# Far messages of a four-layer graph kernel: preparation placed ahead of the choice of path, three-row corrections from bfloat16 parts, sums turned under the last unit, and row algebra on pairs of columns

## The chip, the cores and the metric

One core of one Trainium2 chip runs the whole program. The metric is the device time of that core in microseconds. Engines are TensorE (PE; its weight loads are PEld), VectorE (DVE), ScalarE (ACT), GpSimd (POOL) and SyncE (SP), which issues most transfers. They share only semaphores: each engine runs its own list of instructions in order.

## The reference, cut to what matters

Four graph layers over 2048 nodes with 128 features, each followed by `x = layernorm(x + layer(x, adj))`. The change lies in layer 1, a hyperbolic attention:

```python
x_tan = _logmap0(x, c)
x_loc = _logmap(x[:, None, :], x[None, :, :], c)
left = x_tan @ att_w[:d]
right = x_tan @ att_w[d:]
att = sigmoid(left[:, None] + right[None, :] + att_b) * adj
support_t = einsum('ij,ijd->id', att, x_loc)
return _proj(_expmap(x, support_t, c), c)
```

The logarithmic map between two nodes, summed over all neighbours j of a node i, is a message; its weight depends on the distance of the two nodes, on the sigmoid and on the adjacency. After layernorm the rows are long (squared norm 128), so a short form holds ("far"), in which the weight is a cubic in a scaled distance. The exponential map and the projection afterwards need only a few scalars for each node: x.x, x.t, t.t and the sum s1 of the weights.

## The kernel before, in words

Nodes are in T = 16 tiles of 128; NB = 4 banks hold 4 tiles (512 columns) each. PSUM is split in two halves of 2048 columns, ACC and WRK. The features XC have nodes on partitions. S holds one column block of 16 floats (one per tile) for each named scalar (`c_("alpha")` and so on). `link` makes each step of an engine wait for the step before it. `raises(name)` and `reached(name)` count up one semaphore for each engine, or for each engine and path, in the order written in STEPS, so a list of instructions on an engine is a fixed order by hand. SBUF beyond the adjacency is one arena; `at(kib, cols)` names a place in it, and places are used again and again.

Stage one, up to line 1529: adjacency transposed, layer 0, normalisation in four banks (`normalise(0, n, LS)`), and for each bank the eight dot products with the attention vector (`attention_products`, scratch in G4). VectorE then waits for late weights (s_w1, s_w3; the first is loaded after the last bank), makes x2, pn, m1, ScalarE makes the norm and two logarithms for an artanh (L1128 to L1133), and VectorE makes the logits lc and rc and counts the nodes for which the far form holds. TensorE sums the count over partitions (L695), VectorE compares and writes PATH. Then every engine loads PATH into a register (`general_path`, L349) and branches.

The far path (L756 on TensorE, L1191 on ScalarE, L1602 on VectorE) begins with preparation:
- VectorE: alpha = 1/m1; XM = XC * alpha; diagonal matrices DGA and DGE of alpha and of exp(-left); small columns.
- TensorE: transposes of XM into ACC (L561); rows of alpha and of exp(-left) over all partitions as products of ones with the diagonals (`wide`, L567).
- ScalarE: XTh, the bfloat16 part of XM transposed; XA and CA, operands of 65 rows that carry corrections to the distances in rows 0, 32 and 64; ELR.
- VectorE: XTl, then the low parts of a row of XA and of CA (one partition, 2048 columns each), then XMD, the features of the message product.

Then come H * T = 32 units of 128 source nodes by U = 1024 target nodes. In unit u TensorE makes the distances (L777, six matmuls, and L781, two with the corrections), the adjacency in float32 (L792) and the message sums of the unit before (L803); ScalarE makes the sigmoid (a logarithm and an exponential) and a square; VectorE has three passes of 1024 columns. After 16 units the sums of the first half are copied to FT.

Behind the loop ScalarE copies the second half to FT, TensorE turns 16 tiles (L556, by CENTRE, which takes the mean off) and sums the weights (L821), VectorE scales the turned sums to TN and takes 16 dots with XC, ScalarE squares 16 tiles. The paths join. VectorE goes through a chain of steps on 16 columns (L1657 to L1712) to two factors, ca and cb, for each node, with two visits to ScalarE, and then makes the new features bank by bank. When VectorE has raised tangent_ready, GpSimd starts to lay down constants for the sort of layer 2 (L452 to L472); one of these is a memset of SW, 128x2048 bfloat16 (L466).

Of the kernel before, what the change touches and what calls it, by code (L numbers as in the profile page):

```python
# [7 lines left out]
BF16 = mybir.dt.bfloat16  # L8
# [6 lines left out]
P = 128  # L15
# [8 lines left out]
BANK = 512  # L24
# [10 lines left out]
COLS = ["rs", "lnr", "d", "sq", "rs2", "d2", "mean", "var", "lnv", "rstd", "x2", "pn", "ipn", "la", "lb",  # L35
# [9 lines left out]
    "tensor": ["norms_T", "index_lanes_T", "far_total", "wgT", "logit_weights", "xw", "column_logits_T",  # L45
# [3 lines left out]
        "degree1", "index_lanes_T_copied", "norm", "artanh_logs", "wgT_copied", "logit_weights_copied", "w_norm", "w_exp", "r_inverse_norm",  # L49
# [5 lines left out]
        "norm2", "norm_clipped", "far_counted", "path_chosen", "tangent_ready",  # L55
# [12 lines left out]
    "far_tensor": ["scaled_T", "alpha_rows", "left_rows", "far_sums_back", "far_weight_sums"],  # L68
    "far_scalar": ["left_right", "scaled_T_high", "alpha_high", "source_row", "source_row_high",
        "left_rows_copied", "far_sums0", "far_sums1", "far_tangent_squared"],  # L70
    "far_vector": ["scaled", "far_diagonal", "left_diagonal", "far_biases", "scaled_T_low", "alpha_low",
        "source_row_low", "message_features", "far_tangent"],
# [3 lines left out]
def gnn_stack_program(nc, x, adj, w1, b1, w2, b2, att_w, att_b, wg, a_vec, w_self, w_neigh, out):  # L76
# [6 lines left out]
    with ExitStack() as ctx:  # L83
# [40 lines left out]
        AUGS, AUGB = KQ[:, 3:4], KQ[:, 4:5]  # L124
# [31 lines left out]
        AUG = 65  # L156
# [4 lines left out]
        BLOCK_PICK, PICK_DRAFT = NORMS[:, 64:64 + T // 2].bitcast(BF16), NORMS[:, 96:96 + T]  # L161
# [34 lines left out]

        XMD = tiles(at(8, N))
# [3 lines left out]
        XM, DGA, DGE, CF = tiles(at(32, N)), tiles(at(40, N)), tiles(at(48, N)), at(56, N)  # L201
        fV = [at(32, U), at(36, U), at(48, U)]
        fM = [at(40, U), at(44, U), at(56, U)]
        IDB, CENTRE = at(52, P, BF16), at(53, P)
# [106 lines left out]

        def bc(n):
            return c_(n).unsqueeze(2).to_broadcast([P, T, D])
# [86 lines left out]
        def _(pool):  # L400
# [10 lines left out]
            for v in range(3):  # L411
                link(nc.gpsimd.affine_select(out=PICK_DRAFT, in_=PICK_DRAFT, compare_op=ALU.not_equal, fill=1.0,
                                             base=-T * v, pattern=[[-1, T]], channel_multiplier=1))
            nc.gpsimd.tensor_copy(BLOCK_PICK, PICK_DRAFT).then_inc(raises("selector"), 1)
# [28 lines left out]
            with pool.If(general):  # L443
                for u in range(H * T):
# [66 lines left out]
        def _(pe):  # L511
# [181 lines left out]

            pe.wait_ge(*reached("far_counted"))
            nc.tensor.matmul(WRK[:, 0:1], ones[:, :], c_("far")[:, 0:1], start=True, stop=True).then_inc(raises("far_total"), 1)  # L695
            with pe.If(general_path(pe)):
                pe.wait_ge(*normalised(0))
# [58 lines left out]
            with pe.Else():  # L756
                pe.wait_ge(*reached("scaled"))
                transposes(ACC, lambda t: XM[:, t, :]).then_inc(raises("scaled_T"), 1)
                pe.wait_ge(*reached("far_diagonal"))
                wide(WRK, ones[:, :], flat(DGA), N).then_inc(raises("alpha_rows"), 1)  # L760
                pe.wait_ge(*reached("left_diagonal"))
                pe.wait_ge(*reached("scaled_T_low"))
                wide(ACC, ones[:, :], flat(DGE), N).then_inc(raises("left_rows"), 1)
                pe.wait_ge(*reached("alpha_low"))
                pe.wait_ge(*reached("source_row_low"))

                def distance(u):
# [28 lines left out]
                def far_messages(u):  # L796
# [7 lines left out]
                    ins.then_inc(s_fmm, 1)  # L804
# [5 lines left out]
                for u in range(H * T):  # L810
# [9 lines left out]
                for t in range(T):  # L820
                    ins = nc.tensor.matmul(WRK[:, t:t + 1], FT[:, t * P:(t + 1) * P], ones[:, 0:1], start=True, stop=True)  # L821
                ins.then_inc(raises("far_weight_sums"), 1)
# [195 lines left out]
        def _(act):  # L1018
# [26 lines left out]
            def tangent_squares():  # L1045
                for t in range(T):
# [86 lines left out]
            f(c_("lb"), c_("pn"), ACT.Ln, bias=1.0, scale=-1.0).then_inc(raises("artanh_logs"), 1)  # L1133
            with act.If(general_path(act)):
# [56 lines left out]
            with act.Else():  # L1191
                far_link = linker(act, s_fact)
                far_link(f(c_("e1"), c_("lc"), ACT.Exp, scale=-1.0))
# [810 lines left out]
```

## Time and profile before

| | before |
|---|---|
| runs, median (lowest to highest) | 857.56 us (857.54 to 860.94) |
| profiled execution, its own time | 857.99 us |
| its span, first to last instruction | 856.2 us |
| mean granted clock of TensorE | 0.904 |
| PE / DVE / ACT / POOL busy | 699.1 / 588.8 / 407.5 / 209.0 us |
| chain that ended last | PE 44%, DVE 24%, issue 17%, ACT 7%, POOL 6% |

Busy times say little here, since no engine is busy throughout: the chain of waits runs through all of them. A clock of 1.00 is 2.4 GHz, 0.50 is 1.2 GHz. Rows of a timeline or of the chain begin with the start and the length in us. "issue" in the chain is time in which an engine waited for nothing that the profile shows. An instruction of a helper carries the helper's line: L1022 is every ScalarE activation, L1363, L1366 and L1369 VectorE's `tt`, `ts` and `stt`.

### The profile page before, as it was taken

The page shows a single profiled execution, that of the slowest core. Times are in us where ns is not written, and L with a number is a line of the kernel's source. Part 1 is how long each engine was busy: PE and PEld are TensorE (multiplying, and loading weights), DVE is VectorE, ACT ScalarE, POOL GpSimd, SP SyncE. Part 2 cuts the span into 40 slices and gives each one's busy share as a digit, 9 for nine tenths or more (in the row PEclk, how much of TensorE's full clock was granted, in tenths as well). Part 3 has the DMA queues.
Part 4 walks back from the last instruction along what each step waited for, and adds up shares of the span by engine and source line. Part 5 has one row for each costly group of instructions (what it writes and reads, how often), then busy time and mean ns, then how long its engine had stood idle before and what let it go on. Part 6 is the DMA issues. An engine that isn't in the chain of part 4 may idle for free.

```text
span 856.2 us, 10404 instructions
## 1 busy us (share of the span) xinstructions
PE 699.1 (82%) x3690; PEld 365.9 (43%) x3690; DVE 588.8 (69%) x989; ACT 407.5 (48%) x664; POOL 209.0 (24%) x198
## 2 busy tenths in 40 slices
PE   4788989995993469999994283795989999899895
PEld 3555544442452224444444263342334444344463
DVE  3664059999497668888885867897788778811414
ACT  3776130001214177767763466735677677501314
POOL 3664007776000000000002012764234323200000
PEclk9999999996997589999998565797899999999999
DMA  8862961211000000000000013980000000496001
GB/s 307 297 246 97 421 274 47 56 53 43 1 1 8 3 1 0 1 0 1 1 0 1 1 50 105 419 349 12 0 1 1 1 1 0 168 422 246 1 1 49
DMA packets 20695, 78.90 MB, mean 92 GB/s; under 512 B 2976, under 2 KB 10144, under 8 KB 12448
## 3 DMA queue, kind: packets, MB, share of 16 engines
q1 hardware_dynamic: 15776, 56.17, 17.2%
q0 software_dynamic: 4864, 22.03, 7.0%
q8 instruction: 31, 0.51, 0.3%
q14 instruction: 24, 0.20, 0.1%
HBM read 58.26 MB, written 19.92 MB: 91 GB/s over the span
## 4 chain that ended last, share of the span: by engine, by line
PE 44%; DVE 24%; issue 17%; ACT 7%; POOL 6%; DMA 1%; POOLq 0%; DVEq 0%; SPq 0%; ACTq 0%
PE PS L515 12%; DVE arena L1363 8%; PE PS L803 6%; POOL arena L507 6%; ACT arena L1022 5%; PE PS L577 5%; PE PS L777 4%; PE PS L638 4%; PE PS L598 3%; PE PS L792 3%; DVE arena L1433 2%; DVE arena L1432 2%; DVE arena L1366 2%; DVE arena L1378 1%; PE PS L781 1%
## 5 line engine op out<-in xcount | busy, mean ns | idle before, releaser
L1022 ACT ACTIVATE arena<-PS 128x1024 f32<-128x1024 f32 (+6 forms) x85 | 75.6, 894 | 189.0 <-PE PS L515 52.4
L1022 ACT ACTIVATE arena<-arena 128x128 f32<-128x128 f32 (+16 forms) x129 | 108.7, 844 | 104.2 <-DVE arena L1366 85.8
L515 PE MATMUL PS<-AT,arena 128*128 128x512 bf16 x576 | 130.3, 384 | 11.7 <-DVE arena L1363 11.7
L1022 ACT ACTIVATE arena<-arena,S 128x128 f32<-128x128 f32 (+1 forms) x116 | 84.2, 726 | 30.9 <-DVE S L1366 22.1
L963 PE MATMUL PS<-AT,arena 128*128 x372 | 89.2, 391 | 0.0
L515 PEld LDWEIGHTS PS<-AT,arena 128*128 128x128 bf16 x576 | 55.8, 99 | 76.9 <-issue 13.8
L437 POOL DMA_INDIRECT arena<-in_x_dram,arena x64 | 61.3, 958 | 64.0 <-DVE arena L1433 44.8
L1369 DVE SCALAR_TENSOR_TENSOR arena<-arena 128x1024 f32<-128x1024 f32 (+3 forms) x51 | 61.0, 1196 | 16.6 <-ACT arena L1022 16.1
L1363 DVE TENSOR_TENSOR arena<-PS,arena 128x1024 f32<-128x1024 f32 (+7 forms) x55 | 60.2, 1104 | 11.8 <-PE PS L792 7.3
L1363 DVE TENSOR_TENSOR AT<-PS,AT 128x512 bf16<-128x512 f32 x64 | 40.5, 685 | 34.0 <-ACT AT L1022 33.8
L598 PE MATMUL PS<-ident,arena 128*128 128x128 f32 x256 | 42.4, 313 | 24.6 <-DVE AT L1363 14.3
L638 PE MATMUL PS<-arena 128*128 128x512 f32 x128 | 60.9, 620 | 1.1 <-DVE arena L1433 1.0
L803 PE MATMUL PS<-arena 128*128 128x512 f32 x128 | 60.3, 592 | 1.0 <-DVE arena L1369 1.0
L963 PEld LDWEIGHTS PS<-AT,arena 128*128 x372 | 37.3, 100 | 47.2 <-issue 9.0
L978 PE MATMUL PS<-arena 128*128 128x512 bf16 x192 | 48.1, 388 | 6.8 <-DVE arena L1363 6.5
L777 PE MATMUL PS<-arena 128*128 128x512 bf16 x192 | 48.1, 387 | 5.1 <-DVE arena L1363 4.6
L507 POOL CAST arena<-XC 128x1024 bf16<-128x1024 f32 x22 | 33.5, 1524 | 68.0 <-DVE XC L1369 68.0
L1022 ACT ACTIVATE arena<-PS,S 128x1024 f32<-128x1024 f32 x32 | 35.6, 1113 | 29.0 <-PE PS L781 29.0
L598 PEld LDWEIGHTS PS<-ident,arena 128*128 128x128 f32 x256 | 34.5, 161 | 34.4 <-issue 25.9
L1363 DVE TENSOR_TENSOR arena<-arena 128x1024 bf16<-128x1024 f32 (+10 forms) x46 | 43.7, 960 | 6.5 <-POOL arena L507 5.6
L577 PE MATMUL PS<-AT,arena 128*128 128x512 bf16 x192 | 46.0, 383 | 1.8 <-DVE AT L1363 1.8
L428 POOL TENSOR_TENSOR arena<-arena 128x1024 f32<-128x1024 f32 x16 | 37.6, 2353 | 30.7 <-DVE arena L1405 16.3
(233 smaller groups left out, 1097.1 us busy)
## 6 DMA issues: line engine op xcount, KB each, us to landing
arena<-in_adj_dram SPq DMA_DIRECT2D x16, 1024.0 KB, 6.7
adjacency_transposed<-AT SPq DMA_DIRECT2D x16, 1024.0 KB, 14.8
AT<-adjacency_transposed SPq DMA_DIRECT2D x16, 1024.0 KB, 20.9
arena<-in_x_dram,arena POOLq DMA_INDIRECT x64, 2.5
features<-XC SPq DMA_DIRECT2D x1, 1024.0 KB, 5.1
weighted_features<-arena SPq DMA_DIRECT2D x1, 1024.0 KB, 5.2
out_dram<-XC SPq DMA_DIRECT2D x4, 256.0 KB, 2.3
AT<-adjacency_transposed,arena POOLq DMA_INDIRECT x16, 13.7
```

Source lines behind the costliest of these rows:

```text
L437: nc.gpsimd.indirect_dma_start(out=G4[:, t, m, :], out_offset=None, in_=x, in_offset=bass.IndirectOffsetOnAxis(ap=IDX[:, t, m:m + 1], axis ...
L507: nc.gpsimd.tensor_copy(gH[v % 3], gZ[v % 3]).then_inc(s_gh, 1)
L515: return nc.tensor.matmul(ACC[:, bank(n)], lhs[:, k, :], src[:, k, bank(n)], start=first, stop=k == T - 1 and lhs is XSl and not closing, ...
L577: ins = nc.tensor.matmul(ACC[:, bank(n)], lhs[:, k, :], src_[:, k, bank(n)], start=k == 0 and lhs is X0h and src_ is ATh, stop=k == T - 1 ...
L598: ins = nc.tensor.transpose(WRK[:, k * P:(k + 1) * P], stage[:, t % STAGES, k * P:(k + 1) * P], ident[:, :])
L638: nc.tensor.matmul(dst[:, bank(n)], ZT[:, t * P:(t + 1) * P], ZT[:, bank(n)], start=True, stop=False, skip_group_check=True)
L777: nc.tensor.matmul(dst[:, n * BANK:(n + 1) * BANK], lhs[:, jj], rhs[:, g], start=lhs is XTh and rhs is XTh, stop=False)
L803: ins = nc.tensor.matmul(ACC[:, c], XMD[:, j, :], fM[u % 3][:, c], start=j == 0, stop=j == T - 1)
L963: nc.tensor.matmul(dst[:, n * BANK:(n + 1) * BANK], lhs[:, j:j + T, :][:, bass.ds(k, 1), :].rearrange("p o f -> p (o f)"), AT[:, bass.ds(k ...
L1022: return nc.scalar.activation(out_, in_, func, **kw)
L1363: return nc.vector.tensor_tensor(o, a, b, op)
L1369: return nc.vector.scalar_tensor_tensor(out=o, in0=a, scalar=s, in1=b, op0=op0, op1=op1)
```

## The change

It does four things. First, all preparation of the far loop moves ahead of the branch on every engine, woven into the computation of the choice; the general path, not taken here, waits for it. Second, the correction operands XA and CA have three rows instead of 65: alpha, the source term and exp(-left) are each split by VectorE into bfloat16 parts on 16 columns, turned by one matmul, and spread to rows by 16 small matmuls with a one-hot selector (ROW_PICK, BLOCK_PICK), with no diagonals and no one-partition subtraction. GpSimd makes the second selector at its start. Third, the turning of the first half of the message sums goes under the last unit, and the second half goes on in two banks. Fourth, the columns of S are set in another order, so that steps work on two neighbouring columns at once (`pair`, `both`), and some steps that need no sums go ahead of the branch.

TensorE ahead of the branch:

```diff
+            pe.wait_ge(*reached("alpha_parts"))
+            parts_turned(WRK[0:3 * T, 0:P], ALPHA_PARTS)
+            parts_turned(WRK[0:3 * T, P:2 * P], SOURCE_PARTS).then_inc(raises("alpha_parts_T"), 1)
+            pe.wait_ge(*reached("alpha_parts_T_copied"))
+            rows_spread(WRK, ALPHA_PARTS_T).then_inc(raises("alpha_rows"), 1)
+            pe.wait_ge(*reached("scaled"))
+            transposes(ACC, lambda t: XM[:, t, :]).then_inc(raises("scaled_T"), 1)
+            pe.wait_ge(*reached("alpha_rows_copied"))
             pe.wait_ge(*reached("far_counted"))
             nc.tensor.matmul(WRK[:, 0:1], ones[:, :], c_("far")[:, 0:1], start=True, stop=True).then_inc(raises("far_total"), 1)
+            pe.wait_ge(*reached("left_parts"))
+            parts_turned(WRK[0:3 * T, BANK:BANK + P], LEFT_PARTS).then_inc(raises("left_parts_T"), 1)
+            pe.wait_ge(*reached("left_parts_T_copied"))
+            pe.wait_ge(*reached("path_chosen"))
+            rows_spread(WRK, SOURCE_PARTS_T).then_inc(raises("source_rows"), 1)
+            pe.wait_ge(*reached("scaled_T_low"))
+            for t in range(T):
+                ins = nc.tensor.matmul(ACC[:, t * P:(t + 1) * P], BLOCK_PICK[0:3 * T, t:t + 1].to_broadcast([3 * T, P]), LEFT_PARTS_T,
+                                       start=True, stop=True)
+            ins.then_inc(raises("left_rows"), 1)
             with pe.If(general_path(pe)):
...
-                        ins = nc.tensor.matmul(dst[:, n * BANK:(n + 1) * BANK], CA[0:AUG, jj], XA[0:AUG, g],
+                        ins = nc.tensor.matmul(dst[:, n * BANK:(n + 1) * BANK], CA[0:3, jj], XA[0:3, g],
...
+                far_sums_turned(range(T // H)).then_inc(raises("far_sums_back0"), 1)
                 far_messages(H * T - 1)
-                pe.wait_ge(*reached("far_sums1"))
-                by_tile(ACC, tile_of(FT), CENTRE).then_inc(raises("far_sums_back"), 1)
...
+                far_weights(range(T // H))
+                for h in range(UB):
+                    pe.wait_ge(*reached(f"far_sums{h + 1}"))
+                    far_sums_turned(bank_tiles(UB + h)).then_inc(raises(f"far_sums_back{h + 1}"), 1)
+                far_weights(range(T // H, T)).then_inc(raises("far_weight_sums"), 1)
```

ScalarE:

```diff
             f(c_("pn"), c_("la"), ACT.Exp, scale=0.5).then_inc(raises("norm"), 1)
+            act.wait_ge(*reached("alpha_parts_T"))
+            act.wait_ge(*reached("alpha_parts"))
+            copy(PARTS[0:3 * T, 96:224].bitcast(BF16), WRK[0:3 * T, 0:2 * P]).then_inc(raises("alpha_parts_T_copied"), 1)
+            act.wait_ge(*reached("alpha_rows"))
+            copy(XA[0:3, :], WRK[0:3, :]).then_inc(raises("alpha_rows_copied"), 1)
             act.wait_ge(*reached("norm_clipped"))
...
+            f(LOGIT_EXPS, LOGIT_EXPS, ACT.Exp, scale=-1.0).then_inc(raises("left_right"), 1)
+            act.wait_ge(*reached("scaled_T"))
+            copy(XTh, ACC).then_inc(raises("scaled_T_high"), 1)
+            act.wait_ge(*reached("left_parts_T"))
+            copy(LEFT_PARTS_T, WRK[0:3 * T, BANK:BANK + P]).then_inc(raises("left_parts_T_copied"), 1)
+            act.wait_ge(*reached("source_rows"))
+            copy(CA[0:3, :], WRK[0:3, :]).then_inc(raises("source_rows_copied"), 1)
+            act.wait_ge(*reached("left_rows"))
+            copy(ELR, ACC).then_inc(raises("left_rows_copied"), 1)
             with act.If(general_path(act)):
...
+                for h in range(UB):
+                    act.wait_ge(*reached(f"far_bank{UB + h}_summed"))
+                    copy(FT[:, bank(UB + h)], ACC[:, bank(h)]).then_inc(raises(f"far_sums{h + 1}"), 1)
+                act.wait_ge(*reached("far_tangent0"))
+                tangent_squares(range(T // H))
```

VectorE (the dots' scratch moves from G4 to PRODUCT; the waits for s_w1 and the last bank's dots move down):

```diff
+            link(nc.vector.reciprocal(c_("alpha"), c_("m1")))
+            link(nc.vector.tensor_copy(ALPHA_PARTS[:, 0:2, :], c_("alpha").unsqueeze(1).to_broadcast([P, 2, T])))
+            link(tt(ALPHA_PARTS[:, 2, :], c_("alpha"), ALPHA_PARTS[:, 0, :], ALU.subtract))
+            link(ts(SOURCE, c_("alpha"), -1.0, -0.5, ALU.mult, ALU.add))
...
+            tt(XM, XC[:, :, :], bc("alpha"), ALU.mult).then_inc(raises("scaled"), 1)
             dve.wait_ge(*reached("norm"))
             ts(c_("pn"), c_("pn"), ARTANH_MAX, None, ALU.min, ALU.bypass).then_inc(raises("norm_clipped"), 1)
+            attention_products(NB - 1)
             dve.wait_ge(*reached("artanh_logs"))
...
+            dve.wait_ge(*reached("left_right"))
+            link(nc.vector.tensor_copy(LEFT_PARTS[:, 0, :], c_("e1")))
...
             nc.vector.tensor_copy(PATH, c_("cd", 0, 1)).then_inc(raises("path_chosen"), 1)
...
+            tt(XTl, ACC, XTh, ALU.subtract).then_inc(raises("scaled_T_low"), 1)
+            dve.wait_ge(s_w1, 32)
...
+            tt(XMD, XM, bc("cd"), ALU.add).then_inc(raises("message_features"), 1)
             with dve.If(general_path(dve)):
...
+            stt(c_("s1"), c_("xt"), -2.0, c_("s1"), ALU.mult, ALU.add).then_inc(raises("tangent_ready"), 1)
+            link(tt(pair("d"), pair("xt"), both("al"), ALU.mult))
+            link(tt(pair("rs2"), pair("x2"), both("s1"), ALU.mult))
+            link(tt(pair("xw"), pair("d"), pair("rs2"), ALU.subtract))
...
+            link(stt(c_("k"), c_("th"), -0.5, c_("im"), ALU.add, ALU.mult))
+            link(tt(pair("xw"), pair("xw"), both("k"), ALU.mult))
+            link(tt(c_("ww"), c_("ww"), c_("k"), ALU.mult))
             link(ts(c_("xw"), c_("xw"), 2.0, 1.0, ALU.mult, ALU.add))
```

From the join of the paths to the factors of the new features the chain has 34 VectorE steps instead of 51.

## Rows read from the trace of the kernel before

**Rows 1.** Windows: stretch, us; busy of each engine; TensorE's clock; DMA.
```profile
275.00:284.10 9.10, 0.59 (x2) 0.50 (x2) 5.94 (x39) 1.08 (x5) 0.00 (x0) 0.50 0.05 14
321.00:342.00 21.00, 21.00 (x80) 9.54 (x79) 18.85 (x16) 15.48 (x15) 0.00 (x0) 1.00 0.00 0
523.80:525.50 1.70, 1.69 (x16) 1.42 (x14) 1.56 (x5) 0.00 (x0) 0.00 (x0) 0.50 0.53 150
```

**Rows 2.** Chain of waits ahead of the loop: start, us, what.
```profile
277.63 0.58 issue
...
285.10 3.49 issue
...
291.23 3.67 PE PS L561 x16
...
302.77 2.30 DVE arena L1363
...
310.51 1.16 ACT arena L1022
```

**Rows 3.** Timeline, 274 to 314 us: last bank, choice, first unit.
```profile
274.56 1.12 DVE L1366 TENSOR_SCALAR XC<-arena,S 128x128 f32<-128x128 f32 x4 [0.46 <-ACT S L1022]
...
283.95 0.15 DVE L1550 CAST KQ<-S 128x1 int32<-128x1 f32 x1
...
288.21 0.46 ACT L1022 ACTIVATE S<-S 128x16 f32<-128x16 f32 x2 [7.67 <-issue]
...
298.85 1.87 ACT L1022 ACTIVATE arena<-PS 65x2048 bf16<-65x2048 f32 x1 [2.04 <-PE PS L567]
...
307.52 2.72 PE L777 MATMUL PS<-arena 128*128 128x512 bf16 x6 [4.56 <-DVE arena L1363]
...
313.78 1.23 DVE L1369 SCALAR_TENSOR_TENSOR arena<-arena 128x1024 f32<-128x1024 f32 x1 [3.35 <-ACT arena L1022]
```

**Rows 4.** Timeline of TensorE at 524 us, matmuls of 48 rows.
```profile
523.79 1.70 PE L875 MATMUL PS<-arena 48*128 48x128 bf16 x14
```

**Rows 5.** Chain of waits behind the loop.
```profile
450.79 2.00 PE PS L803 x4
...
453.88 3.85 PE PS L556 x32
...
457.83 2.30 DVE arena L1363
...
460.15 4.79 ACT arena L1022 x32
```

**Rows 6.** Timeline behind the loop: message matmuls of unit 30, weight sums.
```profile
447.92 1.88 PE L803 MATMUL PS<-arena 128*128 128x512 f32 x4
...
457.56 3.63 PE L821 MATMUL PS<-ones,arena 128*128 128x1 f32 x32
```

**Rows 7.** Groups by form, 200 to 500 us: xcount, busy us, mean ns, idle before.
```profile
L1373 DVE SCALAR_TENSOR_TENSOR arena<-XC,arena 128x128 f32<-128x128 f32 x48 | 10.9, 286 | 0.2
...
L1022 ACT ACTIVATE arena<-PS 128x512 f32<-128x512 f32 x10 | 5.9, 594 | 16.8 <-PE PS L686 11.2 <-PE PS L834 5.0 <-PE PS L840 0.5
...
L1363 DVE TENSOR_TENSOR arena<-XC,S 128x512 f32<-128x512 f32 x4 | 2.8, 692 | 0.5 <-ACT S L1022 0.4
```

**Rows 8.** Timeline of the algebra, 465 to 479 us.
```profile
465.26 0.17 DVE L1366 TENSOR_SCALAR S<-S 128x16 f32<-128x16 f32 x1 [1.41 <-ACT arena L1022]
...
465.55 1.86 DVE L1363 TENSOR_TENSOR S<-S 128x16 f32<-128x16 f32 x9
...
469.09 1.80 POOL L466 MEMSET arena<- 128x2048 bf16 x1
...
469.19 1.74 DVE L1366 TENSOR_SCALAR S<-S 128x16 f32<-128x16 f32 x1 [0.28 <-ACT S L1022]
...
478.40 0.88 DVE L1366 TENSOR_SCALAR arena<-XC,S 128x128 f32<-128x128 f32 x4
```

**Rows 9.** Timeline of GpSimd's start.
```profile
10.23 4.83 POOL L428 TENSOR_TENSOR arena<-arena 128x1024 f32<-128x1024 f32 x2 [5.50 <-DMA arena<-in_adj_dram]
```

More of the change, by code:

```diff
@@ L54 @@
     "vector": ["norm_parts", "nearest_d2", "degree1_sum", "index_lanes", "degree_parts",
-        "norm2", "norm_clipped", "far_counted", "path_chosen", "tangent_ready",
+        "norm2", "alpha_parts", "scaled", "norm_clipped", "far_logits", "far_counted", "left_parts", "path_chosen", "scaled_T_low", "message_features", "tangent_ready",
         "w_norm2", "w_norm_clipped", "r_norm2",
@@ L195, in gnn_stack_program @@
         TN = tiles(at(48, N))
+        PARTS = at(62, 512)
+        ALPHA_PARTS, SOURCE_PARTS, LEFT_PARTS = (PARTS[:, 24 * i:24 * (i + 1)].bitcast(BF16).rearrange("p (v t) -> p v t", v=3)
+                                                 for i in range(3))
+        ALPHA_PARTS_T, SOURCE_PARTS_T, LEFT_PARTS_T = (PARTS[0:3 * T, 96 + 64 * i:160 + 64 * i].bitcast(BF16) for i in range(3))
+        LEFT_REST, SOURCE = PARTS[:, 288:288 + T], PARTS[:, 304:304 + T]
+        PRODUCT = at(52, 2 * TPB * D).rearrange("p (t f) -> p t f", f=D)
         XMD = tiles(at(8, N))
@@ L200, in gnn_stack_program @@
         XA, CA = at(24, N, BF16), at(28, N, BF16)
[L201 to L202 removed]
+        XM = tiles(at(32, N))
+        fV = [at(48, U), at(32, U), at(36, U)]
         fM = [at(40, U), at(44, U), at(56, U)]
[L204 removed]
+        IDB, CENTRE = at(52, P, BF16), at(60, P)
         XTf, H1T = at(24, N), at(24, N)
@@ L310, in c_, with pair, both @@
             return S[:, COLS.index(n), lo:hi]
+        def pair(n):
+            return S[:, COLS.index(n):COLS.index(n) + 2, :]
+        def both(n):
+            return c_(n).unsqueeze(1).to_broadcast([P, 2, T])
+        LOGIT_EXPS = S[:, COLS.index("e1"):COLS.index("e1") + 2, :]
         def bc(n):
@@ L756, in _ @@
             with pe.Else():
[L757 to L765, printed above, removed]
+                pe.wait_ge(*reached("source_rows_copied"))
                 def distance(u):
@@ L803, in far_messages, with far_sums_turned, far_weights @@
                         ins = nc.tensor.matmul(ACC[:, c], XMD[:, j, :], fM[u % 3][:, c], start=j == 0, stop=j == T - 1)
-                    ins.then_inc(s_fmm, 1)
+                        if u == H * T - 1:
+                            ins.then_inc(raises(f"far_bank{UB + n}_summed"), 1)
+                    if u < H * T - 1:
+                        ins.then_inc(s_fmm, 1)
+                def far_sums_turned(tiles_):
+                    for t in tiles_:
+                        ins = nc.tensor.matmul(WRK[:, t * P:(t + 1) * P], FT[:, t * P:(t + 1) * P], CENTRE, start=True, stop=True)
+                    return ins
+                def far_weights(tiles_):
+                    for t in tiles_:
+                        ins = nc.tensor.matmul(ACC[:, U + t:U + t + 1], FT[:, t * P:(t + 1) * P], ones[:, 0:1], start=True, stop=True)
+                    return ins
                 distance(0)
@@ L1646, in _ @@
                 far_link(ts(c_("alpha"), c_("alpha"), -2.0 * CUBIC_A, None, ALU.mult, ALU.bypass))
-                dve.wait_ge(*reached("far_sums_back"))
-                tt(TN, tiles(ACC), bc("alpha"), ALU.mult).then_inc(raises("far_tangent"), 1)
-                dve.wait_ge(*reached("far_tangent"))
-                far_link(tangent_products())
+                for h, own in enumerate((range(T // H), bank_tiles(UB), bank_tiles(UB + 1))):
+                    rows = slice(own[0], own[-1] + 1)
+                    scale = c_("alpha")[:, rows].unsqueeze(2).to_broadcast([P, len(own), D])
+                    dve.wait_ge(*reached(f"far_sums_back{h}"))
+                    tt(TN[:, rows, :], tiles(WRK)[:, rows, :], scale, ALU.mult).then_inc(raises(f"far_tangent{h}"), 1)
+                    dve.wait_ge(*reached(f"far_tangent{h}"))
+                    ins = tangent_products(own)
```

198 lines of the change are left out of this document (86 added, 112 removed), and 2 rows, old and new, of the table COLS.

## The prediction, made before the change was run

> **What bounds the kernel now.** The program is one long chain on one core, so I read the chain of waits first, then the timeline where it changes engine. The change touches two stretches of it. The first runs from the last normalised bank of layer 0 (274.56 + 1.12 = 275.7 us) to the first far unit, whose first VectorE step starts at 313.78 [rows 3]. In it the path is chosen at 284.1 [rows 3], the engines fetch the far body (3.49 us of issue in the chain, ScalarE starting 4.1 us after the choice), and only then come the scaling, the transposes, the rows by matmul, three ScalarE copies and two VectorE subtractions over one partition, 2.3 us each, one of them shown [rows 2, 3]. Every engine idles here in turn, and TensorE stands at 1.2 GHz (clock 0.50) before the choice [rows 1]; the first unit's matmuls still go at half speed, six in 2.72 [rows 3]. The second runs from the last message matmul (450.79) to the first bank of new features (478.40) [rows 5, 8]: sums copied, turned, scaled and squared one after the other, then small algebra of 16 columns at 0.21 us a step [rows 8]. Between the two lie 32 units in which TensorE is busy 21.0 of 21.0 us at clock 1.00 [rows 1]; no unit's work changes but for a correction matmul with 3 rows instead of 65.
>
> The sum is made against the profiled run's 857.99 us (span 856.2 and 1.8 around it); the median of the runs is 857.56, 0.4 lower, inside what I can work out.
>
> **Part 1, ahead of the loop.** The change starts the preparation right after normalisation. I walk the new order in the clock of the old trace.
> VectorE: x2 to m1, then reciprocal and five steps on parts: ten steps of 0.21 (reciprocal 0.28) from 275.7 give alpha_parts at 277.9. The wait for the late weights, which cost 0.58 here [rows 2], now stands after the choice, where they landed long before. XM takes 2.3 like every pass over 2048 columns [rows 2], to 280.2; the clip and eight dots at 0.23 [rows 7] end at 282.3.
> TensorE turns the parts (0.4), ScalarE copies them (0.4), 16 matmuls of 48 rows spread them. At 1.2 GHz (clock 0.50 from 523.8 [rows 1]) such matmuls cost 0.12 each, 14 in 1.70 [rows 4], so 1.9: rows at 280.6. ScalarE copies 3x2048 in 1.87 like the 65x2048 [rows 3], to 282.5, and the two logarithms end at 283.0. VectorE waits 0.7 for them: this copy is a new thing queued ahead of the logarithms.
> From there VectorE needs six steps to far_logits (284.3), seven more to far_counted (285.8), four for the left parts (286.6), two for the choice: 287.0. The choice therefore comes 2.9 us later than now. Meanwhile TensorE transposes XM (3.67 [rows 2], 280.6 to 284.3) and ScalarE copies it (284.6 to 286.5). TensorE now also waits for the copy of the alpha rows (282.5) ahead of far_total; the transposes hide that.
> After the choice: two steps, then XTl 2.29, ending at 289.7. TensorE spreads the source rows (287.2 to 289.1), then waits for XTl since ACC holds it, and spreads the left rows to 291.6. ScalarE copies CA (to 291.0) and ELR (291.6 to 293.5). VectorE goes on with the weights' wait, six small steps, IDB, CENTRE and XMD, to 293.9: off the chain, as unit 0 needs it only through the adjacency and sigmoid of unit 1.
> Now the branch. ScalarE's cost 4.1 (choice 284.1, first instruction 288.21 [rows 3]). No row shows whether the jump and fetch can run beside ScalarE's last copy. If they cannot, sigmoid(0) starts at 293.5 + 4.1 = 297.6, its two passes, the square and VectorE follow as now at a distance of 3.27 (310.51 to 313.78 [rows 2, 3]): first step at 300.9. If they can, TensorE is later: left rows issued 291.3 + 4.1 = 295.4, the cold distance of 3.57 (six matmuls from 307.52 take 2.72, two more follow [rows 3]), square 1.15: 300.1. I take the middle, 300.5. **Gain 13.3 us**, bounds 12.9 and 13.7 by this alone. The small matmuls are the other unknown: if TensorE is already at 2.4 GHz by the source rows, 0.8 less; if each group goes at 0.2 a matmul, 1.3 more for each of three groups. TensorE's own branch is seen only as at most 7.1 (choice to the transposes at 291.23 [rows 2]), 3.0 more than I take. So part 1 is worth 6 to 14.5.
>
> GpSimd's start grows by five short steps of at most 0.3. Its first real work waits 5.50 for the adjacency [rows 9], which hides all of it; without that cover it would cost 1.5. Moving the dots' scratch from G4 to PRODUCT costs nothing: the same eight dots on one engine.
>
> **Part 2, the loop.** Nothing. The 3-row matmul streams the same 512 columns. If the array's time depended on rows, 64 matmuls would gain; nothing in the profile says so, and I take zero. Buffers fV change places, with the same three in rotation.
>
> **Part 3, behind the loop.** Turning the first eight tiles (half of 3.85 [rows 5], 1.9) is placed under the last unit, after messages(30), which start at 447.92 [rows 6] and take four passes of 0.43, to 449.6. The last weights are ready at 450.75, so the last messages start at 451.6, 0.8 later than 450.79 [rows 5]: part of the cover is missing, and this is its price. Their banks are summed at 452.6 and 453.5; ScalarE copies each (0.59 [rows 7]) to 453.2 and 454.1. TensorE first does eight weight sums (half of 3.63 [rows 6]) to 455.1, then four tiles to 456.1 and four to 457.1, then eight weight sums to 458.9. VectorE scales the first half at 451.8 to 453.0 and has its eight dots at 454.8; the quarters arrive at 456.3 and 457.2, each with 0.69 for the scale [rows 7] and 0.9 for dots. ScalarE squares at 0.30 a tile (4.79 for 16 [rows 5]): eight to 456.5, four to 458.2, four from 458.6 to 459.8. That is last, where now the squares end at 464.94. With the same 0.3 to leave the branch VectorE begins at 460.1 instead of 465.26 [rows 8]. **Gain 5.1 us**. Bounds 4 (each hand-over 0.2 longer) to 5.9 (the turn costs the last messages nothing).
>
> **Part 4, the algebra.** Now 465.26 to 478.40 is 13.1 [rows 8]. After: from the s1 step seven steps to w_norm2 (1.5); ScalarE meanwhile has the two WG copies, which may hold its logarithm back by some 0.4; the two functions 0.5, three steps 0.7, an exponential 0.25, then th, reciprocal, k, xw, ww: 4.5 after the start, all but the functions at the 0.21 of nine in 1.86 [rows 8]. There stands the memset of SW, which starts 3.66 after tangent_ready and takes 1.80; a VectorE tensor_scalar of 0.17 that began 0.10 after it took 1.74, until it ended [rows 8]. The new order also meets it with a tensor_scalar (xw), so VectorE is held until 5.7. That swallows whatever the steps ahead of it save or lose. Then 14 steps (3.15), 0.5 on ScalarE, three steps (0.65): 10.0. A step on a pair is 32 columns instead of 16, by the 128x512 row 0.02 more [rows 7, 8]. **Gain 3.1 us**. Bounds: 2.3, if pairs cost 0.08 more each, to 3.9, if the memset catches a later step and holds it for less.
> What the memset holds can be read two ways. The row shows only a tensor_scalar held. If any step of VectorE were held, ww would be, 0.2 earlier, and both it and xw would follow at 5.7: a gain of 2.9. The Trainium skill, "SBUF — State Buffer", section "Who interferes with whom", says that a two-input VectorE operation contends with GpSimd only where GpSimd reads, not where it only writes, while tensor_scalar can take the shared ports. By that rule the gain is 3.1 as above; the row agrees as far as it goes.
>
> **Sum.** 13.3 + 5.1 + 3.1 = 21.5, so 857.99 - 21.5 = 836.5 us. What follows 478.40 hangs on it, with no transfer landing late there in the chain, so it only moves.
> On the branch the trace shows 3.49 of issue and the choice to ScalarE 4.1 [rows 2, 3]. The Trainium skill, "Runtime: NRT & Kernel Launch", section "Instruction fetch mechanics", says that a taken branch whose target is outside the fetched window stalls for a fetch. That speaks against putting work ahead of the branch in place of beside it. If instead the target were at hand the jump would cost under 1 us and the sum would be 833; the row agrees with the stall.
>
> **Rivals.**
> A. *The relay is slower than walked.* The new preparation is a hand-over of some twelve steps among three engines at the low clock. For it: each of the three row groups and TensorE's branch is bounded only loosely. Against: 0.12 a matmul was seen at clock 0.50 [rows 1, 4]. All at their ends: 3.9 + 3.0 later, 843.4. Half of it: 840.
> B. *The part ahead of the choice hides nothing.* If each engine's work ahead of its branch had to be fetched as the far body was, three fetches of 3.5 on the chain would cost 10.5 more, and with A's 6.9 the gain falls to 4: 854, no change. Against: straight code runs with 0.02 between steps all over the chain.
> C. *The loop goes cold.* The correction matmuls now use 3 of 128 rows. If the chip counted that as less activity and granted 1.2 GHz in the loop, TensorE, busy throughout, would need up to twice the 4.3 us of a unit: 138 us more over 32 units, about 974. It decides from five such units on, which cost 21.5. Against: two of a unit's fourteen matmuls, a tenth of its 4.3 us, are concerned, and the others keep it at 1.00 [rows 1].
> D. *The stall goes.* If the memset misses the tensor_scalar and the source rows find a fast clock, 1.4 + 0.8 + 0.8 more is gained: 833.5.
>
> **How the numbers follow.** Forecast (834.5 to 839): 0.60. A: 0.20. D: 0.12. B: 0.04. C: 0.02, and 0.02 that the far path is left or some other thing is slower. The range of 832.5 to 843 leaves out B, C and the ends of A and D. A measurement of this kernel can tell about 0.5%, 4.3 us, from no change; faster by more than that holds for the forecast, A and D and a little of B, 0.93; within it 0.03; slower 0.04.
>
> **What would show it.** Right: far_total's matmul near 286; VectorE's first unit step at 300 to 301; the loop again 137 us; last messages starting 0.8 after their weights; the algebra 10.0 long with one tensor_scalar of about 1.3 us in it. Wrong: TensorE's first distance after 297 (branch), row groups over 2.5 us (A), gaps of 3 us ahead of the branch (B), units over 4.3 us (C), no held step (D).

## The result, and the profile after

The changed kernel takes **847.09 us** (median of 843.26 to 849.83), against 857.86 for the kernel before over the runs made beside it: a ratio of 0.986, with an interval of 0.984 to 0.988. It is faster by 1.4%, half of what was forecast, and 847.09 lies outside the range of 832.5 to 843. The profiled run took 843.26 (span 841.5), the lowest of the four.

I read the stages off VectorE's timelines of both kernels, from the end of its last normalised bank of layer 0 to the first bank of new features behind the loop. The algebra is counted from its step on s1, 465.35 in the kernel before:

```
stage, us                                         before   after   gain
start to the last normalised bank                 275.68  275.11    0.57
to the first unit's VectorE step (part 1)          38.10   23.55   14.55
the 32 units (part 2)                             136.95  146.10   -9.15
to VectorE's start of the algebra (part 3)         14.62    9.18    5.44
the algebra, to the first new bank (part 4)        13.05    9.96    3.09
from there to the end                             377.80  377.60    0.20
span                                               856.2   841.5    14.7
```

Three parts came as walked or a little better. The loop, which I had put at nothing, took 9.15 us back. TensorE stays busiest, in the page of the profile after (busy time, share, instructions):

```profile
PE 699.9 (83%) x3673; PEld 360.2 (43%) x3725; DVE 577.8 (69%) x980; ACT 406.1 (48%) x665; POOL 211.0 (25%) x203
```

**Ahead of the loop** (answers to [rows 2, 3]), the timeline after:

```profile
278.22 1.86 PE L723 MATMUL PS<-arena 48*3 48x128 bf16 x16 [0.47 <-ACT arena L1079]
...
285.97 0.15 DVE L1623 CAST KQ<-S 128x1 int32<-128x1 f32 x1
...
290.72 1.88 ACT L1079 ACTIVATE arena<-PS 128x2048 f32<-128x2048 f32 x1 [0.49 <-PE PS L743]
...
294.12 2.34 PE L820 MATMUL PS<-arena 128*128 128x512 bf16 x5 [3.44 <-issue]
...
294.22 1.15 ACT L1079 ACTIVATE arena<-arena,S 128x1024 f32<-128x1024 f32 x1 [1.62 <-issue]
...
298.66 1.23 DVE L1432 SCALAR_TENSOR_TENSOR arena<-arena 128x1024 f32<-128x1024 f32 x1 [5.87 <-ACT arena L1079]
```

The rows by 16 matmuls take 1.86, as forecast; the choice ends 11.0 us after the last bank (11.3 forecast). ScalarE leaves its last copy at 292.60 and starts in the far body 1.62 us later, TensorE 3.44 us after its last work. That the branch lies in part beside the copy is tested below.

**The loop** (answers to [rows 1]): the window, then TensorE's matmuls and its weight loads of one unit after.

```profile
321.00:342.00 21.00, 20.89 (x75) 7.96 (x75) 17.00 (x15) 14.00 (x15) 0.00 (x0) 1.00 0.00 1
```
```profile
330.75 1.46 PE L820 MATMUL PS<-arena 128*128 128x512 bf16 x6
332.14 0.60 PE L824 MATMUL PS<-arena 3*128 3x512 bf16 x2
332.68 1.98 PE L846 MATMUL PS<-arena 128*128 128x512 f32 x4
334.50 1.03 PE L835 MATMUL PS<-AT,arena 128*128 128x512 bf16 x4
...
332.14 0.11 PEld L824 LDWEIGHTS PS<-arena 3*128 3x128 bf16 x2 [0.42 <-issue]
332.67 0.30 PEld L846 LDWEIGHTS PS<-arena 128*128 128x128 f32 x2 [0.42 <-issue]
```

The same rows of the kernel before:

```profile
330.59 1.46 PE L777 MATMUL PS<-arena 128*128 128x512 bf16 x6
331.88 0.60 PE L781 MATMUL PS<-arena 65*128 65x512 bf16 x2
332.32 1.88 PE L803 MATMUL PS<-arena 128*128 128x512 f32 x4
334.03 1.03 PE L792 MATMUL PS<-AT,arena 128*128 128x512 bf16 x4
...
331.67 0.32 PEld L781 LDWEIGHTS PS<-arena 65*128 65x128 bf16 x2
332.10 0.41 PEld L803 LDWEIGHTS PS<-arena 128*128 128x128 f32 x2
```

The clock is 1.00 and TensorE is as good as never idle (20.89 of 21.00 us), yet a unit takes 4.60 instead of 4.31. From start to start the six matmuls take 1.39 instead of 1.29, the two corrections 0.54 instead of 0.44, the four messages 1.82 instead of 1.71. Before, the load of the correction's weights began 0.21 us ahead of its matmul, under the matmul still running, and so did that of the messages. After, both begin with the matmul that needs them. (PEld is the weight loads, the stationary operand of a matmul.)

Not all 9.15 us come in this way. By the starts of VectorE's last step in each unit, the first two distances of each half of the loop are 3.70 to 3.71 us in the kernel before, set by VectorE's own three passes, and but for the very first one they are 3.70 to 3.78 after. The first distance of all went from 3.70 to 4.84, since the six distance matmuls of unit 1 still ran at half clock after, in 2.75. after_64rows below starts with 3.71 like the kernel before, and its loop is 8.6 longer: that is the price of the rows without the slow start. One slow distance among the first two is there in all three profiles with 3 rows in this order (4.84, 5.18 and 5.01), but not in the one with 64, and in one of the six with 65 (4.70, in a65_branch_waits below); whether the rows have a part in it stays open.

**Behind the loop** (answers to [rows 5, 6, 8]), the timeline after:

```profile
443.67 1.95 PE L854 MATMUL PS<-arena 128*128 128x128 f32 x16
...
445.45 1.88 PE L846 MATMUL PS<-arena 128*128 128x512 f32 x4
...
453.94 0.17 DVE L1432 SCALAR_TENSOR_TENSOR S<-S 128x16 f32<-128x16 f32 x1 [0.45 <-ACT arena L1079]
...
457.73 1.80 POOL L489 MEMSET arena<- 128x2048 bf16 x1
457.75 0.40 DVE L1426 TENSOR_TENSOR S<-S 128x32 f32<-128x32 f32 x2
...
458.19 1.37 DVE L1429 TENSOR_SCALAR S<-S 128x16 f32<-128x16 f32 x1
...
459.59 0.40 DVE L1426 TENSOR_TENSOR S<-S 128x16 f32<-128x16 f32 x2
...
463.90 0.87 DVE L1429 TENSOR_SCALAR arena<-XC,S 128x128 f32<-128x128 f32 x4
```

VectorE starts the algebra 9.18 us after its last unit step, and one tensor_scalar under the memset takes 1.37, as forecast.

### The profile page after: what moved, and what is told of

Read it like the earlier page. It is cut to its first block, busy times and chain, and to the rows that moved or that the text cites. A ratio compares the mean times of both kernels' runs of the same rounds, so it can differ in the third digit from the quotient of the medians.

```text
span 841.5 us, 10422 instructions
## 1 busy us (share of the span) xinstructions
PE 699.9 (83%) x3673; PEld 360.2 (43%) x3725; DVE 577.8 (69%) x980; ACT 406.1 (48%) x665; POOL 211.0 (25%) x203
## 4 chain that ended last, share of the span: by engine, by line
PE 45%; DVE 23%; issue 17%; ACT 6%; POOL 6%; DMA 1%; POOLq 0%; SPq 0%; DVEq 0%; ACTq 0%
PE PS L538 12%; PE PS L846 7%; DVE arena L1426 7%; POOL arena L530 6%; PE PS L820 5%; PE PS L600 4%; ACT arena L1079 4%; PE PS L661 4%; PE PS L835 3%; DVE arena L1496 3%; DVE arena L1495 2%; PE PS L621 2%; PE PS L824 2%; DVE arena L1441 2%; DVE AT L1426 1%
## 5 line engine op out<-in xcount | busy, mean ns | idle before, releaser
L1079 ACT ACTIVATE arena<-PS 128x1024 f32<-128x1024 f32 (+8 forms) x89 | 78.2, 883 | 187.5 <-PE PS L538 52.4
L1079 ACT ACTIVATE arena<-arena 128x1024 f32<-128x1024 f32 (+16 forms) x128 | 106.8, 835 | 98.3 <-DVE arena L1429 85.5
L538 PE MATMUL PS<-AT,arena 128*128 128x512 bf16 x559 | 127.7, 382 | 13.2 <-DVE arena L1426 12.3
L1426 DVE TENSOR_TENSOR arena<-PS,arena 128x1024 f32<-128x1024 f32 (+6 forms) x54 | 57.9, 1081 | 13.1 <-PE PS L835 12.4
L846 PE MATMUL PS<-arena 128*128 128x512 f32 x128 | 63.3, 617 | 0.0
L621 PE MATMUL PS<-ident,arena 128*128 128x128 f32 x256 | 40.6, 300 | 26.3 <-DVE AT L1426 14.3
L661 PE MATMUL PS<-arena 128*128 128x512 f32 x128 | 60.5, 616 | 1.1 <-DVE arena L1496 1.1
L621 PEld LDWEIGHTS PS<-ident,arena 128*128 128x128 f32 x256 | 32.1, 154 | 36.8 <-issue 26.6
L1426 DVE TENSOR_TENSOR arena<-arena 128x1024 bf16<-128x1024 f32 (+9 forms) x47 | 41.8, 899 | 7.5 <-POOL arena L530 6.5
L600 PE MATMUL PS<-AT,arena 128*128 128x512 bf16 x185 | 45.0, 382 | 2.3 <-DVE AT L1426 2.0
L1079 ACT ACTIVATE AT<-PS 128x1024 bf16<-128x1024 f32 x32 | 32.3, 1020 | 26.6 <-PE PS L621 26.3
```

The lines of the kernel that those rows point to most:

```text
L538: return nc.tensor.matmul(ACC[:, bank(n)], lhs[:, k, :], src[:, k, bank(n)], start=first, stop=k == T - 1 and lhs is XSl and not closing, ...
L600: ins = nc.tensor.matmul(ACC[:, bank(n)], lhs[:, k, :], src_[:, k, bank(n)], start=k == 0 and lhs is X0h and src_ is ATh, stop=k == T - 1 ...
L621: ins = nc.tensor.transpose(WRK[:, k * P:(k + 1) * P], stage[:, t % STAGES, k * P:(k + 1) * P], ident[:, :])
L661: nc.tensor.matmul(dst[:, bank(n)], ZT[:, t * P:(t + 1) * P], ZT[:, bank(n)], start=True, stop=False, skip_group_check=True)
L846: ins = nc.tensor.matmul(ACC[:, c], XMD[:, j, :], fM[u % 3][:, c], start=j == 0, stop=j == T - 1)
L1079: return nc.scalar.activation(out_, in_, func, **kw)
```

## The experiments

Line numbers move by a few between the kernels. Theory 1 was, from the rows above: 3 rows instead of 65 put 0.1 us more at three places of each unit. before_3rows leaves out two of the three corrections to the distances.

**The one edit on the old kernel, and its undoing on the new one.**

```
before_3rows   -  tensor.matmul(dst[...], CA[0:AUG, jj], XA[0:AUG, g], ...)
               +  tensor.matmul(dst[...], CA[0:3, jj], XA[0:3, g], ...)
after_65rows   -  tensor.matmul(dst[...], CA[0:3, jj], XA[0:3, g], ...)
               +  tensor.matmul(dst[...], CA[0:65, jj], XA[0:65, g], ...)
               +  copy(tiles(XA)[0:65], zeros...)   # ScalarE, idle stretch
               +  copy(tiles(CA)[0:65], zeros...)
```

> The kernel before with one edit: the correction matmuls of the far loop read 3 rows of CA and XA instead of 65 (so two of the three corrections to the distances are left out). Theory 1 (a matmul on 3 rows between matmuls on 128 rows costs: the weight loads on either side are no longer pulled ahead): the unit goes from 4.31 to 4.60 us, 9 us in all, 866 to 867 us. Theory 2 (the rows are innocent, the longer unit comes from the other places of the buffers fV and of the operands, or from what lies in them): unit 4.31, time as before, 858.

> The changed kernel with the correction matmuls on 65 rows again; ScalarE writes zeros to rows 0 to 64 of XA and CA in two idle stretches during the normalisation of layer 0, so the products are the same. Theory 1: unit 4.31 instead of 4.60, 32 units, 9.4 us less than the changed kernel: 834 us against its fastest run of 843.3. Theory 2: unit still 4.60, 843 to 850.

before_3rows: 871.32 us, ratio 1.014 (1.012 to 1.016), where 866 to 867 was expected; its loop 146.96 instead of 136.95. The span of its profile is 16.0 us longer: 10.0 in the loop, 2.3 ahead of the last bank and 3.7 behind the first new bank; the last two vary from profile to profile, as shown below. after_65rows: **835.65 us, ratio 0.972 (0.971 to 0.974)**; its loop 136.94. Matmuls and loads of one unit of the latter:

```profile
330.64 1.46 PE L820 MATMUL PS<-arena 128*128 128x512 bf16 x6
331.93 0.60 PE L824 MATMUL PS<-arena 65*128 65x512 bf16 x2
332.37 1.88 PE L846 MATMUL PS<-arena 128*128 128x512 f32 x4
334.08 1.03 PE L835 MATMUL PS<-AT,arena 128*128 128x512 bf16 x4
...
331.72 0.31 PEld L824 LDWEIGHTS PS<-arena 65*128 65x128 bf16 x2
```

The gaps are gone, and the correction's load begins ahead again. The longer unit comes from the number of rows and from nothing else of the change; that one edit makes the old kernel slower.

**How many rows, and how far one kernel repeats.** after_64rows is the kernel above with 64 in place of 65; after_again is the changed kernel as it is.

> As the 65-row kernel, with 64 rows. Theory 1 has two forms: if what counts is that the operands fit in half the rows of the array, 64 rows cost as much as 3 (unit 4.60, 843 us or more); if it is a quarter, 64 rows are as good as 65 (unit 4.31, 834 us). Theory 2: no difference from 65 rows.

> The changed kernel as it is, to see its spread of 843.3 to 849.8 us in a second set of runs, and to have a second profile. Theory 3: the 6 us lie in one stretch in which the granted clock of TensorE comes back later or is lost (mean clock 0.902 against 0.910, that is some 7 us more at half speed). Theory 4: they lie evenly over the span, or in transfers, with the same clock stretch by stretch.

after_64rows took 848.16 (0.987; 0.986 to 0.989), its loop 145.54:

```profile
334.30 0.60 PE L824 MATMUL PS<-arena 64*128 64x512 bf16 x2
334.83 1.98 PE L846 MATMUL PS<-arena 128*128 128x512 f32 x4
...
334.30 0.11 PEld L824 LDWEIGHTS PS<-arena 64*128 64x128 bf16 x2 [0.42 <-issue]
```

One row less brings all three gaps back, at the same size as with 3 rows (0.53 from the corrections to the messages, as with 3). So it is a step between 64 and 65 rows, not a price per row. after_again: 851.22, loop 146.44; its gaps in parts 1, 3 and 4 were 23.57, 9.18 and 9.96, the same as in the first profile to 0.02. Its last bank came at 278.10 instead of 275.11.

**Per change of height, or per short matmul?** Both have the unit's distance by banks: three of 128 rows, a correction, three of 128, a correction.

```
     -  for lhs, rhs in (...):                 +  for n in range(UB):
     -      for n in range(UB): matmul         +      for lhs, rhs in (...): matmul
     -  for n in range(UB): correction(n)      +      correction(n)
```

> The changed kernel (correction on 3 rows), computing the same, with the distance's eight matmuls of a unit in the order of the banks: three of 128 rows, the correction of 3, and again, where the changed kernel has six of 128 and then the two of 3. The number of matmuls and weight loads is the same; the stream goes from tall to short and back twice a unit instead of once. Theory: the cost belongs to each change between more than 64 rows and at most 64, since a weight load can't then go ahead of the running matmul. Once a unit it was 4.60 - 4.31 = 0.29 us; twice it is 0.58: unit 4.89, loop 146.1 + 9.2 = 155.3, median 847 + 9 = 856. Rival: each short matmul costs its part wherever it stands, as its own load is late: two of them either way, unit 4.60, median 847.

> The control: the same order by banks with the correction on 65 rows (zeros written into the rows between), computing the same. Both theories: the stream never goes below 65 rows, so the unit stays at 4.31, the loop at 136.9 and the median at 835.7, the kernel with 65 rows in the old order. If the order by itself cost something, as the next matmul adds into the bank that the last one is still writing, it would show here, and would have to be taken off the other run's difference.

The control stayed at 835.78 (0.973; 0.970 to 0.976), unit 4.31. With 3 rows it was 855.35 (0.995; 0.993 to 0.997), loop 151.53, and one unit of it:

```profile
330.99 1.98 PE L844 MATMUL PS<-arena 128*128 128x512 f32 x4
332.81 1.03 PE L833 MATMUL PS<-AT,arena 128*128 128x512 bf16 x4
333.68 0.81 PE L820 MATMUL PS<-arena 128*128 128x512 bf16 x3
334.42 0.39 PE L822 MATMUL PS<-arena 3*128 3x512 bf16 x1
334.74 0.82 PE L820 MATMUL PS<-arena 128*128 128x512 bf16 x3
335.49 0.38 PE L822 MATMUL PS<-arena 3*128 3x512 bf16 x1
335.81 1.98 PE L844 MATMUL PS<-arena 128*128 128x512 f32 x4
```

A unit is 335.81 - 330.99 = 4.82. Theory 1 had 4.89, the rival 4.60: the cost goes with the changes of height, since the same 14 matmuls with the same loads cost 0.22 more by their order alone. I had doubled all three gaps. Only the gaps at the changes double, from two to four of 0.1 (two in, two out), while the one inside the messages, the f32 matmuls that follow, stays one: 4.31 + 5 x 0.1 = 4.81. The median came near (855.35, 856 expected); the loop took 151.53 and not 155.3, since that sum doubled the third gap too and counted all 32 units.

The extra 0.1 of the f32 group lies in its first matmul: in the changed kernel the next one starts 0.53 behind it, the others 0.43. An f32 weight load takes 0.19 in these profiles, a bf16 one 0.10, so one reading fits all five tenths: at a change of height the whole load is exposed, 0.1 in front of a bf16 matmul and 0.2 in front of an f32 one. No run tests it against a fixed price of another kind.

**What varies from run to run.** Theory 3 was the clock behind the loop. a65_kept_busy adds 56 throwaway matmuls on zeros ahead of the next stage of TensorE and 8 ahead of each further bank.

> The 65-row kernel plus throwaway matmuls of zeros on TensorE, 56 while the algebra runs and 8 ahead of each later bank, none of them on the path if they fit (14 us into some 16). So far the part behind the algebra took 377.7 us in four profiles and 381.5 to 381.8 in two, and the slow ones had TensorE at clock 0.50 until later in the stage of the row logits. Theory 3 (the spread there is the clock's return): the rest falls to 374 us or less and the time to 830 to 832, with less spread than the 834.2 to 836.4 of the 65-row kernel. Theory 4 (the spread has another source): no change or 1 to 2 us more.

837.39 (0.975; 0.973 to 0.977): no gain. The windows of that kernel:

```profile
463.00:470.00 7.00, 4.82 (x33) 3.35 (x32) 5.62 (x28) 5.08 (x22) 0.00 (x0) 1.00 0.00 1
470.10:477.10 7.00, 6.04 (x23) 3.38 (x25) 2.07 (x7) 1.19 (x2) 0.00 (x0) 0.76 0.53 150
```

The clock was up at 463, where it had been 0.50 without them, and came down again in the next stretch; and the last group of 8 stood itself ahead of the last bank's transposes, for 2.12 us. What the profiles do show: from the first new bank to the rank stage (TensorE's next matmuls of one column) 25.7 to 26.0 us in six profiles (both kernels among them), 27.6 with the throwaway matmuls, and 29.0 to 29.5 in the five others: both kernels by banks, the one with the later memset, before_3rows and after_64rows. In after_64rows the second pair of the rows' broadcasts still runs at half speed, 2.06, where after_again has 1.10. Together with a last bank of layer 0 that ends at 275.1 to 278.1 this is most of the spread between the profiles; why the clock returns now early, now late, stays open.

**The held step of the algebra.** GpSimd's memset of SW is made to wait for r_norm2.

```
     +  pool.wait_ge(*reached("r_norm2"))
        link(nc.gpsimd.memset(SW, 0.0))
```

> The 65-row kernel with GpSimd's memset of SW behind the second visit to ScalarE (r_norm2). The algebra took 9.95 us with a tensor_scalar held for 1.37 us. Theory 5 (the memset holds that step and nothing else does): 1.2 us less, algebra 8.75 us, time 834.4 against 835.6. If the memset now holds the tensor_scalar passes of the first bank instead, the gain is given back there, up to 1.6 us. Rival: the step is slow in itself (a full queue, the read after the pair step): no change, 9.95.

836.76 (0.974; 0.972 to 0.976), the algebra 10.05 instead of 9.95:

```profile
449.52 0.17 DVE L1433 TENSOR_SCALAR S<-S 128x16 f32<-128x16 f32 x1
...
452.94 1.80 POOL L490 MEMSET arena<- 128x2048 bf16 x1 [4.04 <-DVE S L1433]
453.35 1.42 DVE L1433 TENSOR_SCALAR S<-S 128x16 f32<-128x16 f32 x1 [0.53 <-ACT S L1080]
```

The step that was held before (1.37) now takes its 0.17, and the next tensor_scalar under the memset takes 1.42 until the memset ends. The holding is the memset's (so the two engines share more than semaphores), and moving it by 4 us only changed the victim: VectorE has a tensor_scalar every few steps. The gain of 1.2 us that was expected did not come.

**The order of TensorE behind the loop.** All 16 weight sums are put behind the turned sums.

```
        far_messages(H * T - 1)
     -  far_weights(range(T // H))
        ... far_sums_turned(...)
     -  far_weights(range(T // H, T))
     +  far_weights(range(T))
```

> The 65-row kernel with all 16 weight sums behind the turned tiles instead of eight between. The gap from the last unit to the algebra was 9.19 us. Theory 6 (eight weight sums, 1.8 us, stand in front of the tiles that ScalarE waits for): the first quarter comes 1.8 us earlier, ScalarE's squares then run without a gap, 0.9 us less: 8.3 us. Rival: the weight sums become last: 9.2 us or more.

834.65 (0.973; 0.969 to 0.977), the part 8.98 instead of 9.19: 0.2 us, not 0.9. VectorE's row shows what is last now:

```profile
440.49 4.15 PE L859 MATMUL PS<-ones,arena 128*128 128x1 f32 x32
...
444.75 0.17 DVE L1428 TENSOR_TENSOR S<-PS,S 128x16 f32<-128x16 f32 x1 [1.39 <-PE PS L859]
```

The squares end 7.8 us after the last unit step instead of 8.8, and the weight sums, 32 passes of one column in 4.15 us, end 0.7 behind them.

**Does the branch run beside the engine's own copy?** ScalarE waits for the end of its own last copy before it reads the register of the path.

```
        copy(ELR, ACC).then_inc(raises("left_rows_copied"), 1)
     +  act.wait_ge(*reached("left_rows_copied"))
        with act.If(general_path(act)):
```

> The 65-row kernel with ScalarE held ahead of its branch until its last copy is done. In the changed kernel ScalarE's first far instruction came 3.5 us after the left rows and 1.6 us after its 1.9 us copy. Theory 7 (register load, jump and fetch run beside the engine's copy): now they follow it, ScalarE starts 1.9 us later and the first unit step comes 0.9 to 1.0 us later, since TensorE's distance was last by 0.9; from last bank to first unit 22.9 becomes 23.8. Rival: the branch was never beside the copy: no change.

839.65 (0.978; 0.976 to 0.980), against 835.65 without the wait:

```profile
292.22 1.88 ACT L1079 ACTIVATE arena<-PS 128x2048 f32<-128x2048 f32 x1 [0.49 <-PE PS L743]
298.05 1.15 ACT L1079 ACTIVATE arena<-arena,S 128x1024 f32<-128x1024 f32 x1 [3.94 <-issue]
```

3.94 us from the copy's end to the far body, where it was 1.60 to 1.62: load of the register, jump and fetch do run beside the copy when nothing stops them. The first unit comes 24.77 after the last bank instead of 22.88, 1.9 later where 0.9 to 1.0 was expected: ScalarE came 2.3 later, not 1.9, and TensorE had been last by only 0.5. The loop takes 138.16 instead of 136.94. The second number has its place in TensorE's windows of that kernel, and in its row of the second unit:

```profile
302.00:304.00 2.00, 0.19 (x2) 0.09 (x2) 1.93 (x3) 1.97 (x3) 0.00 (x0) 0.98 0.00 0
304.00:306.00 2.00, 2.00 (x5) 0.60 (x6) 2.00 (x2) 1.97 (x3) 0.00 (x0) 0.50 0.00 0
...
303.92 1.89 PE L835 MATMUL PS<-AT,arena 128*128 128x512 bf16 x4 [1.81 <-DVE arena L1430]
```

TensorE had come ahead, stood 1.81 us for VectorE, and went on at 0.50, the four matmuls in 1.89, where after_65rows stays at 1.00 from 302 on and needs 1.04. The two places make 3.1 of the 4.0 us between the medians.

## Why the prediction was wrong

Forecast 836.5, profiled 843.26, a difference of 6.8: the loop +9.15, part 1 -1.25, the stage ahead of it -0.6, part 3 -0.3, what follows -0.2.

**Part 2 is the step that failed.** It said: "Nothing. The 3-row matmul streams the same 512 columns", looked only for a gain, and put the term at nothing without pricing the change of rows in the stream. The streaming was right (two in 0.60 in both kernels). What was missed is what stands between the matmuls: the unit grew by 0.29, and the loop by 9.15 in the profile, of which the rows are 8.6 as after_64rows shows. In this stream the loads at these places began under the matmul ahead; where the height goes to 64 rows or fewer, and again where it comes back, they begin with their own matmul, and 0.1 us appears at three places a unit. That the late load makes the gap is read from the rows; what the runs prove is that the gap goes with the change of height. With 65 rows and the rest of the change, 835.65 was measured, 0.9 from the forecast. (That agreement is partly luck: part 1 gave some 1.9 more than forecast in that profile, and the last bank stood 2.3 later.)

The trace of before held the price, in a stage that I did not read. TensorE's timeline of before in layer 0's selection, where matmuls of 48 and 64 rows stand between those of 128:

```profile
190.61 3.70 PE L638 MATMUL PS<-arena 128*128 128x512 f32 x8
194.24 1.06 PE L643 MATMUL PS<-arena 48*128 48x128 bf16 x16
...
216.30 0.62 PE L653 MATMUL PS<-arena 64*128 64x128 bf16 x8
216.85 2.76 PE L515 MATMUL PS<-AT,arena 128*128 128x512 bf16 x12
219.55 0.62 PE L653 MATMUL PS<-arena 64*128 64x128 bf16 x8
```

The windows of both places show clock 1.00. Twelve bf16 matmuls at 0.215 (six in 1.29 above) are 2.59; the short ones start after 2.70, which is 0.11 late. Eight short ones of 128 columns, a quarter of 512, would be 0.43 at that rate; the tall ones start 0.55 after the first of them, 0.12 late on the way back. Eight f32 at 0.43 (four in 1.71) are 3.43; the short ones start after 3.63: 0.1 for the change, 0.1 inside the f32 group. Those numbers would have given 0.3 a unit.

The Trainium skill, "TensorEngine Tiling (Array Packing)", section "Tiling Modes", lists row tilings of 128, 64 and 32 rows and says under "Key Properties" that changing the tiling mode drains TensorE. The runs here agree with the place of the step, between 64 and 65 rows, and give a price, 0.1 us a change in a full stream (0.2 into f32). The kernels set no tiling by hand: that their matmuls of up to 64 rows are taken as such a mode, and that the gap is such a drain, is an inference from that step and no run here shows it. The Trainium skill, "TensorE: Matmul & The Clock Gate", Part 2, says of the weight load that its time goes with the columns and that the number of rows doesn't matter. For the length of the load this trace agrees (0.10 at 65 rows, 0.09 at 3). When the load begins is another matter, and there the number of rows did count: 0.21 ahead of its matmul at 65 rows, with it at 64 and 3.

**Part 1** was right, the middle of its range too low by 1.25. The choice ended 11.0 after the last bank where I had 11.3. The open point, whether the branch runs beside ScalarE's copy, was left at the middle of two cases; it can (1.62 against 3.94), and then TensorE is later, as that case said. TensorE's branch took 3.44, not 4.1, and its first distance 3.3, not 3.57. The branch is still a stall on the chain: TensorE's 3.44 stand there bare, and ScalarE's square waits 1.00 for its distance.

**Part 3** was right: last messages 0.7 after their weights (0.8 forecast), start of the algebra at 9.18 (9.35). The run with the sums last adds what comes next: the weight sums, so that taking the gap out of the squares was worth 0.2 and not 0.9.

**Part 4** was right: 9.96 against 10.0, and the held step ended 5.6 us after the start against 5.7. The pairs cost nothing that shows (two steps of 32 columns 0.40, two of 16 columns 0.40). The rule quoted there from the Trainium skill, "SBUF — State Buffer", agrees with this trace: under the memset two tensor_tensor steps took 0.20 each and the tensor_scalar behind them 1.37.

**The rivals.** C asked about the 3 rows and looked for the clock; the clock stayed at 1.00. I had thought of the rows only as activity, and given 0.02 to any harm by them. A (843.4) is near the profiled run, but by accident: the relay was faster than walked, not slower. B and D did not happen.

## What to carry to other kernels

- In a stream where TensorE never waits, price an edit of a matmul by its start-to-start distance, load included. Here fewer rows streamed no faster, and a contraction of 64 rows or fewer (3, 48 and 64 seen) between tall ones cost 0.1 us each way, 0.2 back into f32. Padding it to 65 rows with zeros, written in idle time, took it off: the loop went from 146.10 to 136.94.
- When an edit is costed at nothing, look for its pattern elsewhere in the same trace before taking the zero; here the stage ahead had it.
- Work right ahead of a data-dependent branch can cover part of the branch: ScalarE's stood 1.62 behind a copy of 1.88 and 3.94 where it had to wait for that copy. Such a wait on one's own last instruction cost 4.0 us of the median.

## What was not expected of the hardware

- The step between 64 and 65 rows: unit 4.60 against 4.31, with the same streaming.
- An f32 group behind a short matmul pays 0.1 a second time, inside its first matmul.
- The wait in front of ScalarE's branch cost not only 1.9 us ahead of the first unit but 1.2 more in the loop, where TensorE, left waiting 1.81, went on at half clock for the next unit.
- after_65rows gained 15.6 us of median over after_again (11.4 over the first runs of the changed kernel), of which the loops of the two profiles explain 9.5. The rest lies mostly in runs without a profile, and stays open; so does whether the rows have a part in it.
